# Layer two's value projection: weights standing, 512 tokens moving, then turned back by 128x128 steps

## The edit

For layer two alone (values 128 wide), a chunk's values become one product with the 128 weight columns standing and 512 tokens moving (`value_rows`), a ScalarE copy of the 128x512 result to SBUF, four 128x128 transposes on TensorE into another PSUM bank (`values`), and one ScalarE copy of it into `v_sb`. The order of work changes: chunk 0's rows come behind the first two units of chunk 1, and each later chunk's rows stand before the first unit of the chunk after, their turning behind that unit. `load(0)` stands behind the store of unit 6 instead of unit 8, and the first pair behind work item 13 (of 28) instead of 18 (of 36).

```diff
+        self.v_turned = v_dims == P
+        self.v_steps = NCH if self.v_turned else NT
...
-            work += [("unit", c * MT + m) for m in range(MT)] + [("values", c * QPC + t) for t in range(QPC)]
+            units = [("unit", c * MT + m) for m in range(MT)]
+            if not self.v_turned:
+                work += units + [("values", c * QPC + t) for t in range(QPC)]
+            elif c == 0:
+                work += units
+            elif c == 1:
+                work += units[:2] + [("value_rows", 0), units[2], ("values", 0)] + units[3:]
+            else:
+                work += [("value_rows", c - 1), units[0], ("values", c - 1)] + units[1:]
+        if self.v_turned:
+            work += [("value_rows", NCH - 1), ("values", NCH - 1)]
...
-        start = MT + QPC + EARLY_UNITS - 1 + LOAD_SLOTS
+        start = MT + 2 + LOAD_SLOTS if self.v_turned else MT + QPC + EARLY_UNITS - 1 + LOAD_SLOTS
...
-                    if at[0] == MT + EARLY_UNITS - 1:
+                    if at[0] == (MT + 1 if L.v_turned else MT + EARLY_UNITS - 1):
                         load(0)
-                elif what == "values" and at[0] in (NT // B - 1, NT // B + QPC - 1):
-                    load(1 + at[0] // (NT // B))
+                elif what == "values" and at[0] in (L.v_steps // B - 1, L.v_steps // B + L.v_steps // NCH - 1):
+                    load(1 + at[0] // (L.v_steps // B))
...
+                if at < SCORE_BANKS and L.v_turned:
+                    pe.wait_ge(part_lo, L.units)
+                    pe.wait_ge(v_kept, L.v_steps)
+                elif at < SCORE_BANKS:
                     pe.wait_ge(v_kept, NT - WORK_BANKS + 1 + at)
...
+            def values_by_row(c):
+                if c == 0:
+                    pe.wait_ge(split_lo, qk_jobs + 2 * KD)
+                wait_work_bank("value_rows", c)
+                product(pe, p_work[:, L.work_at["value_rows", c], :],
+                        [(w[2][:, i, :], xT[:, i, c * CH:(c + 1) * CH]) for i in range(KD)]).then_inc(v_done, 1)
+
+            def turn_values(c):
+                pe.wait_ge(rows_kept, c + 1)
+                wait_work_bank("values", c)
+                for i in range(QPC):
+                    turning = pe.transpose(p_work[:, L.work_at["values", c], i * P:(i + 1) * P],
+                                           value_rows[c % 2][:, i * P:(i + 1) * P], C.ident[:, :])
+                turning.then_inc(v_back, 1)
...
+                elif what == "value_rows":
+                    c = at[0]
+                    act.wait_ge(v_done, c + 1)
+                    if c >= 2:
+                        act.wait_ge(v_back, c - 1)
+                    act.activation(value_rows[c % 2][:, :], p_work[:, L.work_at["value_rows", c], :], ACT.Copy
+                                   ).then_inc(rows_kept, 1)
+                elif what == "values" and L.v_turned:
+                    c = at[0]
+                    act.wait_ge(v_back, c + 1)
+                    act.activation(v_sb[:, c * CH:(c + 1) * CH], p_work[:, L.work_at["values", c], :], ACT.Copy
+                                   ).then_inc(v_kept, 1)
```

More of the change, by code:

```diff
@@ L327, in attention_phase @@
         qk_done, v_done, v_kept = sem("qk_done"), sem("v_done"), sem("v_kept")
+        if L.v_turned:
+            rows_kept, v_back = sem("rows_kept"), sem("v_back")
+            value_rows = [attn_area.taken_by(f"{L.name}_value_rows{i}", [P, CH], F32, i * CH) for i in range(2)]
         part_hi, part_lo = sem("part_hi"), sem("part_lo")
@@ L386, in load @@
                     wait_stored(QC * MT)
-                    sp.wait_ge(v_done, NT // B * ((i - 1) // 2 + 1))
+                    sp.wait_ge(v_done, L.v_steps // B * ((i - 1) // 2 + 1))
                 for sub in range(2):
@@ L581, in score @@
                 i, at = slot(n // 2), 2 * (n * S + s) + sub
-                if at < SCORE_BANKS:
+                if at < SCORE_BANKS and L.v_turned:
+                    pe.wait_ge(part_lo, L.units)
+                    pe.wait_ge(v_kept, L.v_steps)
+                elif at < SCORE_BANKS:
                     pe.wait_ge(v_kept, NT - WORK_BANKS + 1 + at)
@@ L597, in sum_up @@
                 if step == 0:
-                    pe.wait_ge(v_kept, NT)
+                    pe.wait_ge(v_kept, L.v_steps)
                 if first and n + qc:
@@ L668, in wait_work_bank @@
                     pe.wait_ge(part_lo, ahead[1] + 1)
+                elif ahead and ahead[0] == "value_rows":
+                    pe.wait_ge(rows_kept, ahead[1] + 1)
                 elif ahead:
@@ L696, in _ @@
                     unit(*at)
+                elif what == "value_rows":
+                    values_by_row(*at)
+                elif what == "values" and L.v_turned:
+                    turn_values(*at)
                 elif what == "values":
```

## What the kernel has to compute

```python
q = (x @ Wq.T).reshape(bsz, tgt, 2 * H, HD)      # 512 wide
k = (x @ Wk.T).reshape(bsz, tgt, 2 * KVH, HD)    # 128 wide
v = (x @ Wv.T).reshape(bsz, tgt, KVH, 2 * HD)    # 128 wide
...
scores = jnp.einsum('bhqd,bhkd->bhqk', q, k) * scale
scores = jnp.where(causal, scores, jnp.finfo(scores.dtype).min)
probs = jax.nn.softmax(scores, axis=-1)
attn_out = jnp.einsum('bhqk,bhkd->bhqd', probs, v)
attn = attn_out[:, 0::2] - lambda_full * attn_out[:, 1::2]
```

## Where the time went without the edit

| | us |
|---|---|
| median of 3 runs | 2339.46 |
| lowest, highest | 2334.36, 2339.69 |
| span of the profiled execution | 2343.7 |
| TensorE busy (share) | 2244.7 (96%) |
| VectorE busy | 1588.8 (68%) |
| ScalarE busy | 1241.6 (53%) |
| GpSimd busy | 930.8 (40%) |

### Profiler output for the unedited kernel

How to read it: one execution, slowest core, us unless ns; L and a number is a source line. 1 busy time by engine, 2 the same in 40 slices (tenths; PEclk the granted TensorE clock), 3 DMA queues, 4 the chain that set the end, 5 groups by cost and what they waited for, 6 DMA issues and landing times. The chain is left out here.

```text
span 2343.7 us, 42028 instructions
## 1 busy us (share of the span) xinstructions
PE 2244.7 (96%) x14576; PEld 1296.7 (55%) x14576; DVE 1588.8 (68%) x3629; ACT 1241.6 (53%) x2486; POOL 930.8 (40%) x767
## 2 busy tenths in 40 slices
PE   6898999999999999799999999978999999999989
PEld 5673333333333333578888888857644444444377
DVE  2246899999999995454444443462489898988567
ACT  3115787878787878342222212251266666767644
POOL 4005888888999999520000000001012121211152
PEclk9999999999999999899999999989799999999999
DMA  5654232223222100220000000004613221230011
GB/s 199 153 146 56 67 45 29 29 40 45 29 29 39 19 2 2 68 72 21 8 27 27 27 27 27 1 1 125 142 19 43 43 40 26 43 44 2 2 45 55
DMA packets 58905, 109.00 MB, mean 47 GB/s; under 512 B 11932, under 2 KB 23196, under 8 KB 58712
## 3 DMA queue, kind: packets, MB, share of 16 engines
q1 hardware_dynamic: 57864, 103.39, 21.4%
q0 software_dynamic: 848, 3.15, 0.4%
HBM read 73.75 MB, written 31.46 MB: 45 GB/s over the span
## 5 line engine op out<-in xcount | busy, mean ns | idle before, releaser
L834 DVE TENSOR_REDUCE l_maxima<-l_p_ring 128x1 f32<-128x512 f32 x1280 | 814.0, 685 | 94.4 <-PE l_p_ring L568 76.9
L770 ACT ACTIVATE l_w_hi_prob<-l_p_work 128x512 f32<-128x512 f32 (+3 forms) x1280 | 600.2, 535 | 217.6 <-PE l_p_work L590 212.0
L568 PE MATMUL l_p_ring<-xT_all 48*128 48x512 f32 (+3 forms) x1680 | 489.9, 419 | 0.0
L590 PE MATMUL l_p_work<-xT_all 50*128 50x512 f32 (+3 forms) x1680 | 471.2, 417 | 0.0
L568 PEld LDWEIGHTS l_p_ring<-xT_all 48*128 48x128 f32 x1680 | 243.2, 185 | 334.3 <-DVE l_maxima L834 205.5
L522 POOL TENSOR_TENSOR l_part<-l_w_hi_prob,l_w_hi_prob 128x1024 f32<-128x1024 f32 x128 | 304.2, 2378 | 191.3 <-ACT l_w_hi_prob L770 151.9
L536 POOL TENSOR_SCALAR_AFFINE_SELECT l_w_hi_prob<-l_w_hi_prob 128x256 f32<-128x256 f32 x256 | 105.7, 419 | 520.8 <-ACT l_w_hi_prob L770 520.8
L522 POOL TENSOR_TENSOR l_part<-x_prob,x_prob 128x1024 f32<-128x1024 f32 x128 | 301.9, 2380 | 19.7 <-ACT x_prob L770 19.4
L590 PEld LDWEIGHTS l_p_work<-xT_all 50*128 50x128 f32 x1680 | 234.8, 185 | 129.9 <-ACT l_w_hi_prob L770 85.5
L770 ACT ACTIVATE x_prob<-l_p_work 128x512 f32<-128x512 f32 x512 | 275.3, 601 | 49.9 <-PE l_p_work L590 49.8
L610 PE MATMUL l_p_work<-l_w_hi_prob,v_all 128*32 128x512 f32 (+3 forms) x1536 | 301.2, 497 | 0.3 <-ACT l_w_hi_sums L723 0.2
(11 more groups left out here) (169 smaller groups left out, 3697.9 us busy)
## 6 DMA issues: line engine op xcount, KB each, us to landing
xT_all<-q_parts SPq DMA_DIRECT2D x180, 128.0 KB
q_parts<-l_part SPq DMA_DIRECT2D x64, 256.0 KB
xT_all<-k_parts SPq DMA_DIRECT2D x90, 128.0 KB
k_parts<-l_part SPq DMA_DIRECT2D x40, 256.0 KB
xT_all<-k_parts SPq DMA_DIRECT2D x90, 64.0 KB
x<-in_x_T SPq DMA_DIRECT2D x4, 1024.0 KB, 11.1
ffn_w<-in_L_ffn_gate_w_T SPq DMA_DIRECT2D x8, 512.0 KB, 3.6
ffn_w<-in_L_ffn_up_w_T SPq DMA_DIRECT2D x8, 512.0 KB, 4.9
```

The costliest lines, as they stand in the source:

```text
L568: filling = pe.matmul(p_ring[:, L.bank_at["maxima", n, u, sub] % L.ring, 0:keys], q[i][rows, n % 2, qt * P:(qt + 1) * P], k[i][rows, L.k_h ...
L590: pe.matmul(p_score[:, at % SCORE_BANKS, off:CH], k[i][rows, L.k_head(n), kt * P:(kt + 1) * P], q[i][rows, n % 2, qc * CH + off:(qc + 1) * ...
L770: act.activation(prob[step % L.prob_ring][:, sub, off:CH], p_score[:, at % SCORE_BANKS, off:CH], ACT.Exp, scale=HD ** -0.5).then_inc(exped, 1)
L834: dve.tensor_reduce(to, scores, AX.X, ALU.max).then_inc(freed, 1)
```

## A guess before measuring

TensorE was taken to set the pace at the change's place. Terms -8 - 3 + 1.5 + 1 = -8.5 us, perhaps another us from clock, gave 2330 us, from 2322 to 2337; faster by over 0.3% had chance 0.62.

## Measured

New time over old: 0.998, so close to no change.

The changed kernel takes 2336.88 us (median of 20 runs, 2333.13 to 2342.30), the kernel before 2343.83 us (20 runs, 2331.39 to 2347.20; the three runs known ahead were among its lower ones). The ratio is 0.998, 95% interval 0.9972 to 0.9988: faster by 0.2%, where 0.4% was forecast (2330.0 against 2339.46). The two medians alone lie 7.0 us apart, where 9.5 us was forecast. The profiled execution after has a span of 2335.4 us, that of before 2343.7 us.

A forecast was written before the change was run, and what follows sets the result against it.

The forecast's parts named there:

- the matmuls saved: Layer two's value blocks on TensorE: each chunk gives back 5.3 - 2.7 - 0.6 = 2.0 us, four chunks 8 us.
- a smaller hole: TensorE before layer two's first maxima: earlier first loads shrink the 5.7 us hole to 2 or 3 us, gaining about 3.
- clock: TensorE's half-clock stretch behind the hole before the first maxima: perhaps shorter, perhaps another us gained.
- the copy of the last chunk: Layer two's last chunk: TensorE waits some 1.5 us for the row copy and the copy of the turned values.
- shift rows: Their DMA starts after the store of unit 18, with less TensorE work to hide behind: about 1 us lost.
- The strongest way to the other side: Stores, first loads and SyncE's in-order issue close up; units wait for part buffers, shift rows come late: kernel at 2341 us.

## Review

### Why only part of the forecast gain came

The prediction put 8 us on the matmuls saved, 3 us on a smaller hole in TensorE's work before the first products for score maxima and about 1 us on clock, took off 1.5 us for the copy of the last chunk and 1 us for shift rows, and forecast 2330 us, 0.4% faster. The kernel became 0.2% faster (ratio 0.998, interval 0.9972 to 0.9988).

**The main cause of the missing part, and the step that failed, is the wait of scores for the shift rows: 1 us was allowed, and it cost 6.1 us more than before (7.4 us against 1.3).** A head's shift row holds its negated score maxima, and its first score waits for the row. The prediction looked at head 0 alone. SyncE issues in program order: the row of head 0, ready at 1657.4 us, went out at 1669.4 behind a load of a later head pair and stores; the row of head 1, ready at 1688.1, went out at 1694.8 behind 28 transfers for far later heads, mostly 0.4 to 0.7 us of issue each, 16 us in all. TensorE waited 1.9 and 5.5 us, and had half its clock from 1697.5 to 1704 us, around the end of the second wait (1699.3 us). In the kernel before this queue cost 1.3 us, since TensorE came later to it. With the two shift rows moved ahead in SyncE's order and nothing else, the changed kernel fell by another 7.7 us, to 2329.09 us and a ratio of 0.995 (0.9934 to 0.9966), and those waits were gone; the same move in the kernel before gave 1.0006 (0.9992 to 1.002). So the queue's order takes from the new form what it does not take from the old one.

**The matmul saving was right, a little small.** Four value tiles took 5.31 us; a chunk's rows and turning take 2.72 + 0.35 us, so four chunks give 9.0 us instead of 8. The old tiles did not go at the pace of their moving columns: a product with 512 of them takes 2.72 / 12 = 0.227 us, so 128 would take 0.057 us at that pace (an estimate), and they took 0.111 us each, with the weight load busy 5.31 of 5.31 us. The Trainium skill, "TensorE: Matmul & The Clock Gate", section "LDWEIGHTS (loading the stationary operand)", lets a load's time go by its columns, by its formula an estimated 107 ns for 128; the trace's pace of 0.111 us for each 128x128 block agrees.

**The gain of 3 us from a smaller hole did not come: this is the second term that was mis-sized.** The wait for the first loads fell from 5.7 to 1.3 us, but TensorE then waited 2.9 us for the maxima of VectorE, a little later in the same stretch, and 1.2 us at 1657.5 us: 5.4 us in place of 5.7. VectorE stood behind a part of a unit, and ScalarE behind the store of that part buffer (5.8 us), which SyncE had put behind the first load. The earlier load alone, in the kernel before, made it slower: 1.0026 (1.0017 to 1.0035), with ScalarE 13.1 us behind one store. With the new form but the load in its old place the hole was 7.9 us, since TensorE came to it sooner (at 1620.3 us against 1626.0), and the kernel took 2338.89 us, 2.1 us more than with the load moved, a difference within the intervals.

**The clock brought about the 1 us allowed, but as the rest of a larger gain and a larger loss.** The kernel before ran 13.5 us (1651.5 to 1665 us) at a granted 0.50 while TensorE was busy all the time; at full clock that work would take half, so an estimated 6.8 us were lost there, and the changed kernel had 1.00 in that place. Behind the first score it lost ground: half clock for 6.0 and 6.5 us in two stretches, against one of 9.5 us before. Over whole launches little is left of it. The time lost to half clock, estimated as span times one minus the mean granted clock, averages 54.3 us in 31 launches of the kernel before and 53.5 and 52.7 us in 20 and 12 of the changed kernel. The rest of the span is 2285.5 us against 2281.4 and 2282.2, 3 to 4 us less, close to what the three terms above give: 9.0 - 6.1 + 0.3 = 3.2 us. With the shift rows moved ahead the two parts are 50.6 and 2276.7 us, so of those 7.7 us some 5 are waits and 2 to 3 clock. What sets the 13.5 us off is not shown: such a stretch came in all three traces with the old value tiles, 10 to 17 us long (in one of them around a hole of 7.2 us), and in none of four with the new, one of which had a 7.9 us hole before the maxima; yet the old tiles of the last chunk, laid between maxima in the same way, ran at 1.00.

**The copy in the last chunk** (1.5 us) can't be told apart in the changed kernel, where TensorE waited for the shift row anyhow. With the shift rows moved ahead, TensorE stood idle 0.4 us before the first score (1670.92 us), just behind the copy into `v_sb` (1670.22 to 1670.82 us); more of the 1.5 us is not seen.

Up to the first score the changed kernel is thus 13.7 us ahead in these two traces: 9.0 and 6.8, with some 2 us lost in waits. The waits at the shift rows and the clock behind leave 9.7 us at their end, 7 us between the medians, and 0.2% by the ratio. The strongest way to the other side, stores, loads and SyncE's order closing up, was the right mechanism; it took a part of the gain instead of all.

### What to carry to other kernels

When work is taken from the engine that sets the pace, look ahead in the queues that feed it: for each transfer it next waits for, compare when the data is ready with when the issue stands in program order, and put the small transfer that is needed now before the large ones needed later. An earlier load isn't free either; in one in-order queue it delays the stores behind it, and through their buffers the engines. A mean clock of 0.8 over a long stretch should be cut into short windows before pricing, since it may hold a stretch at half clock that the change will remove; whether that gain lasts has to be read over whole launches, where here about 1 us of 6.8 was left.

### What the hardware did that was not expected

TensorE was granted 0.50 (1.2 GHz) for 13.5 us in which the profile shows it busy 13.50 of 13.50 us. Just before, from 1638 to 1651.5 us, it had been busy 13.41 of 13.50 us at 1.00 (2.4 GHz). With only the shift rows moved in that kernel it had 0.50 for some 10 us in the same place, again busy throughout. The Trainium skill, "TensorE: Matmul & The Clock Gate", section "What's actually happening", says that activity releases the throttle; the rows behind waits agree (0.50 from 1697.5 to 1704 us of the changed kernel, around the end of the 5.5 us wait), this stretch, as far as busy time shows activity, does not.

A small transfer's place in SyncE's order was worth more than its size: issuing 28 transfers of two loads kept SyncE 16 us (1678.65 to 1694.83). The Trainium skill, "DMA: Bandwidth & Descriptors", section "Issuing engines are not separate DMA queues", calls the issue time that several issuing engines would save usually small relative to the transfer; here it held back a row of four 4 KB transfers by 6.7 us.
